# Cross attention of a fused transformer kernel: one chain piece and one set-up product a unit, identity turns on spare score tiles, a weight split moved forward

## The chip, the cores and the metric

The kernel runs on one core of a Trainium2 chip. A core has five engines with programs of their own: TensorE (PE, matrix products into PSUM), VectorE (DVE), ScalarE (ACT), GpSimd (POOL) and SyncE (SP, which issues DMAs). They meet at semaphores. The metric is device microseconds of one execution.

## What is computed

Two layers follow each other on x (2 x 1024 x 256) with a context of 2 x 77 x 256, all in float32. Shortened from the reference:

```python
def attention(x, ctx, Wq, Wkv, Wo, bo):          # 16 heads of 16, scale 64 ** -0.5
    q = x @ Wq
    k, v = split(ctx @ Wkv, 2)
    return batch_to_heads(softmax(q @ k.T * SCALE) @ v) @ Wo + bo

def geglu_ff(x):
    lin, gelu = split(x @ Wff1 + bff1, 2)
    return (lin * (gelu * sigmoid(1.702 * gelu))) @ Wff2 + bff2

# layer 0
x = attention(ln(x, 1), ln(x, 1), Wq1, Wkv1, Wo1, bo1) + x    # self attention
x = attention(ln(x, 2), context, Wq2, Wkv2, Wo2, bo2) + x     # cross attention, 77 keys
x = geglu_ff(ln(x, 3)) + x
# layer 1: one head of 256, keys and values from the context
Q, K, V = x @ Wq.T + bq, context @ Wk.T + bk, context @ Wv.T + bv
out = softmax(Q @ K.T / 16) @ V @ Wfc.T + bfc + x
return norm_w * out * rsqrt(mean(out * out) + 1e-8)
```

## The kernel before

The kernel is one launch, written engine by engine: five functions hold the five programs, and what an engine does next is fixed by the order in which its function emits instructions. Tables and generators keep the five orders in step. A generator (`chain`, `final_setup`, `norm_steps`) exists once for each engine that has a part in it; it emits a piece and yields, and `advance(generator, n)` calls for n pieces at the same place of every engine's program. `tick(n)` emits up to n steps of a layer norm's short DVE chain.

The tokens are 2048 rows, 16 tiles of 128, or 4 blocks of 512. The 32 (batch, head) pairs form 8 groups (G) of 4 heads. By stages of the span (us): 0 to 88 loads, LN1 and projections; 88 to 437 self attention; 437 to 555 cross attention; 555 to 715 the feed-forward; 715 to 743.5 layer 1's end.

**The cross stage** has 32 units, u = 4G + d, each a call of `cross_unit(G, d, pieces)` on PE, ACT and DVE, after a short stretch ahead of them that issues six score tiles (`S2_LEAD` = 6). On PE a unit holds: the transposed scores of two heads (`scores_t2`, L1034), which for d = 0 wait for the group's maxima by DMA (`load_max_2` on SP, L526 to L532); the score tile of the unit six ahead (`scores_2`, L1023), whose maxima DVE takes (`reduce_2`, L1764); the product with the values for half a group (`weigh_2`, L1043, in d = 0 and d = 2); the turn of a finished output (`turn_out_2`, L1054, in d = 1 and d = 3, read by DVE's `attended_2`, L1713 and L1719); and in d = 2 the turn of the next group's maxima (`turn_max_2`, L1061). ACT takes the exponentials of each unit (`exp_2`, L1379) and copies outputs (L1386).

**Chain pieces** ride on the units. `chain(0, 1)` finishes the second batch of self attention during units 0 to 7: out products (L901), residual adds on DVE (L1657), statistics, root and tokens of LN2 (L1531, L1509 to L1517, L1540), turns of the tokens (L713), and the projections to q2 (L727), each of which goes in two parts to DRAM and back as `load_q2`'s rows (SP, L459). `chain(1, 0)` does the same for the first batch of cross attention up to LN3's turns. `PIECES` (L303) says how many pieces each unit takes; half of them before the unit's other products, half after.

**Set-up products** (`final_setup`, PE at L843, read by DVE at L1738 to L1747) prepare layer 1: kT and vT (4 products, 128 x 154), g (2), cb (1) and vw (2, 256 wide, each with a bias product). Seven are taken ahead of the score tiles n named in `SETUP_TILES` (L306; tile n is issued in unit n - 6), into spare columns of the score banks (`SPARE`); the two of vw follow units (7, 0) and (7, 2) (`SETUPS`).

**POOL** clears buffers at the start, adds the bias rows to x (L621, for n = 0 at the start, for n = 1 as the adds of self attention come), issues the k2 loads (L649), takes maxima of later self attention groups (L663 to L667) and splits the feed-forward weights into a rounded part and a rest: wff2 (L628 and L630, during units 5 to 7, wff2_hi over the buffer of v1) and wff1 (L637, L639, after it).

**The end.** `x_high(0)` (ACT) and `x_low(0)` (DVE) split the first block for the feed-forward; they stand after units (7, 0) and (7, 1). In layer 1 the RMS root is 12 short DVE steps (`l1_root`), the sums of squares come from ACT (`l1_squares`); block 0 is scaled on ACT (`l1_scale`, L1460) and multiplied by the norm weight on POOL (L672), blocks 1, 3 and 2 on DVE (`l1_final`, L1860). SP sends the blocks out in the order 0, 1, 3, 2.

## Time and profile before

| | |
|---|---|
| median of 3 runs | 744.66 us (744.47 to 745.14) |
| the profiled execution | 745.36 us, its span 743.5 us |
| busy in the span | PE 90%, DVE 72%, ACT 65%, POOL 12% |
| mean granted clock of PE | 0.949 |
| self attention, 88 to 437 us | PE 94% busy |
| cross stage, 437 to 555 us | granted clock 0.50 to 1.00 |

All rows are of that one execution. A granted clock of 1.00 is 2.4 GHz, 0.50 is 1.2 GHz; a value between is a mean over a stretch that had both. A timeline row gives start and length in us, the engine, the line, the operation with what it writes and reads, the number of instructions that were drawn together, and in brackets the idle time of the engine before it with what ended it. Lengths of PE rows overlap a little with the next row's start; the distance of starts is the net time.

### The profile page before, as it was taken

The numbers are of one execution on the slowest core, as the hardware profiler recorded it, in microseconds if no ns is written. First come the engines' busy times: TensorE is split into PE (matmuls) and PEld (weight loads), VectorE is DVE, ScalarE is ACT, GpSimd is POOL, SyncE is SP. The second block draws the span as 40 slices with busy tenths as digits, with TensorE's granted clock in tenths as the row PEclk, the third lists the DMA queues.
The fourth block names the chain that finished last, engine by engine and source line by source line (L and its number), as shares of the span: only waits on it lengthen the run. The fifth ranks groups of instructions, "written<-read, shape, count | busy, mean of one in ns | idle before, by whom it ended". The sixth has DMA issues, their size and how long they took to land.

```text
span 743.5 us, 11151 instructions
## 1 busy us (share of the span) xinstructions
PE 670.9 (90%) x4072; PEld 321.4 (43%) x4072; DVE 534.5 (72%) x925; ACT 486.2 (65%) x845; POOL 92.8 (12%) x144
## 2 busy tenths in 40 slices
PE   4989799999999999999999888989989989999991
PEld 2644122222222222222224344344547878888881
DVE  6778999999999999999984538453753844343357
ACT  3542399999999999999998653444674223332374
POOL 2080800000000000000000201570000050000001
PEclk9999599999999999999999999865999999999996
DMA  9557450202020110101000031120000000000003
GB/s 305 195 178 240 100 185 5 69 1 71 1 72 2 44 30 1 30 2 30 1 2 1 29 89 27 55 69 24 2 2 1 0 1 1 1 1 1 1 0 113
DMA packets 35113, 36.87 MB, mean 50 GB/s; under 512 B 6132, under 2 KB 28276, under 8 KB 34804
## 3 DMA queue, kind: packets, MB, share of 16 engines
q1 hardware_dynamic: 33904, 35.87, 15.2%
q0 software_dynamic: 1024, 0.24, 0.3%
q8 instruction: 32, 0.52, 0.3%
q14 instruction: 21, 0.17, 0.1%
q10 hardware_dynamic: 132, 0.07, 0.0%
HBM read 23.09 MB, written 12.74 MB: 48 GB/s over the span
## 4 chain that ended last, share of the span: by engine, by line
PE 66%; DVE 18%; ACT 9%; issue 5%; DMA 1%; SPq 0%; DVEq 0%; ACTq 0%
PE ps L938 15%; PE ps L926 10%; DVE mm L1562 7%; PE ps L727 6%; ACT probs L1324 6%; PE ps L1127 4%; PE ps L1128 4%; PE ps L1129 4%; PE ps L760 4%; PE ps L713 3%; PE ps L1043 3%; PE ps L901 2%; PE ps L1143 2%; PE ps L1142 2%; PE ps L1144 2%
## 5 line engine op out<-in xcount | busy, mean ns | idle before, releaser
L1324 ACT ACTIVATE probs<-ps,unfit 128x512 f32<-128x512 f32 x512 | 311.7, 691 | 29.1 <-PE ps L926 24.6
L1562 DVE TENSOR_REDUCE mm<-ps 128x2 f32<-128x1024 f32 x256 | 299.5, 1219 | 14.4 <-PE ps L760 10.4
L926 PE MATMUL ps<-stack 50*128 50x512 f16 x512 | 147.2, 389 | 7.2 <-ACT probs L1324 1.2
L938 PE MATMUL ps<-probs,v 128*32 128x512 f32 x1024 | 137.6, 609 | 2.7 <-ACT outT L1329 2.7
L760 PE MATMUL ps<-stack 48*128 48x512 f16 x512 | 109.1, 392 | 12.6 <-DVE mm L1562 6.6
L926 PEld LDWEIGHTS ps<-stack 50*128 50x128 f16 x512 | 36.9, 93 | 172.9 <-ACT probs L1324 164.8
L1424 ACT ACTIVATE early<-ps,cols 128x512 f32<-128x512 f32 x32 | 22.1, 690 | 93.1 <-PE ps L1129 93.1
L1822 DVE SCALAR_TENSOR_TENSOR hid<-ps,cols,early 128x512 f32<-128x512 f32 x32 | 24.0, 750 | 74.3 <-PE ps L1129 74.3
L621 POOL TENSOR_TENSOR x<-x,rows 128x512 f32<-128x512 f32 x24 | 30.9, 1314 | 164.8 <-PE ps L1129 91.4
L1127 PE MATMUL ps<-x_hi,wff_hi 128*128 128x512 f32 x128 | 51.3, 401 | 0.1
L1379 ACT ACTIVATE probs<-ps,unfit 96x1024 f32<-96x1024 f32 x32 | 35.5, 1108 | 23.2 <-PE ps L1034 23.2
L1128 PE MATMUL ps<-x_lo,wff_hi 128*128 128x512 f32 x128 | 50.3, 393 | 0.0
L1129 PE MATMUL ps<-x_hi,wff_lo 128*128 128x512 f32 x128 | 50.2, 392 | 0.0
L760 PEld LDWEIGHTS ps<-stack 48*128 48x128 f16 x512 | 26.1, 94 | 54.3 <-DVE mm L1562 30.5
L713 PE MATMUL ps<-ident,tok 128*128 128x128 f32 x160 | 27.0, 313 | 18.2 <-DVE tok L1540 13.9
L663 POOL TENSOR_SCALAR mu<-mm 128x16 f32<-128x16 f32 x13 | 3.3, 254 | 286.9 <-DVE mm L1578 286.9
L938 PEld LDWEIGHTS ps<-probs,v 128*32 128x32 f32 x1024 | 20.6, 108 | 40.7 <-issue 30.8
L1142 PE MATMUL ps<-wff_hi,hid_hi 128*128 128x256 f32 x128 | 37.2, 290 | 0.0
L1143 PE MATMUL ps<-wff_lo,hid_hi 128*128 128x256 f32 x128 | 36.6, 286 | 0.0
L1144 PE MATMUL ps<-wff_hi,hid_lo 128*128 128x256 f32 x128 | 36.2, 283 | 0.0
L901 PE MATMUL ps<-wo,wkv 128*128 128x256 f32 x128 | 33.6, 398 | 2.2 <-DVE x L1657 1.6
L1764 DVE TENSOR_REDUCE mm<-ps 128x8 f32<-128x616 f32 x32 | 25.3, 790 | 11.5 <-PE ps L1023 11.2
(168 smaller groups left out, 863.8 us busy)
## 6 DMA issues: line engine op xcount, KB each, us to landing
v_groups<-early SPq DMA_DIRECT2D x8, 512.0 KB, 3.4
stack<-q_parts SPq DMA_DIRECT2D x64, 64.0 KB, 2.0
v<-v_groups SPq DMA_DIRECT2D x8, 512.0 KB, 4.1
x<-in_x SPq DMA_DIRECT2D x4, 512.0 KB, 7.6
q_parts<-probs SPq DMA_DIRECT2D x8, 256.0 KB, 3.8
k_parts<-probs SPq DMA_DIRECT2D x8, 256.0 KB, 2.5
stack<-k_parts SPq DMA_DIRECT2D x16, 128.0 KB, 2.5
stack<-q_parts SPq DMA_DIRECT2D x64, 32.0 KB, 1.9
```

Source lines behind the costliest of these rows:

```text
L713: mm_ = eng.transpose(ps[:, turn_bank(phase, blk, c), P * t:P * t + P], src, ident[:, :])
L760: mm_ = eng.matmul(ps[:, 2 * s_slot(G, j, i) + tile, :], qs[rows_i, slot, half, q, P * t:P * t + P], stack[rows_i, SLOTS + slot, q, BLK * ...
L926: eng.matmul(ps[:, st_bank(n), :], stack[rows_of(tile, KROWS), SLOTS + slot, q, P * kc:P * kc + P], qs[rows_of(tile, KROWS), slot, half, q ...
L938: mm_ = eng.matmul(ps[32 * h:32 * h + 32, PV, :], v1[:, G % 2, kc, 32 * h:32 * h + 32], probs[:, k % 2, h, :], start=(kc == 0), stop=(kc = ...
L1127: eng.matmul(ps[:, bank, :], wh, xh[:, c, :], start=(c == 0), stop=False)
L1128: eng.matmul(ps[:, bank, :], wh, xl[:, c, :], start=False, stop=False)
L1129: mm_ = eng.matmul(ps[:, bank, :], wl, xh[:, c, :], start=False, stop=(c == NC - 1))
L1142: eng.matmul(out, hh, w2h, start=(f == 0), stop=False)
L1143: eng.matmul(out, hh, w2l, start=False, stop=False)
L1144: mm_ = eng.matmul(out, hl, w2h, start=False, stop=(f == FC - 1))
L1324: eng.activation(probs[:, k % 2, HEADS[h], :], ps[:, st_bank(n), :], ACT.Exp, scale=unfit[:, 0:1]).then_inc(exp_done, 1)
L1562: eng.tensor_reduce(dst, ps[:, 2 * slot:2 * slot + 2, :], AX.X, ALU.max).then_inc(s_red, 1)
```

## The change

- `PIECES`: one piece for each of units 0 to 8, where before unit 0 took two (units 20 and 22 in the second chain); `chain(0, 1)` ends in unit 8 instead of unit 7. In the second chain LN3's turns come in units 29 and 31 instead of 27 and 29.
- `SETUP_TILES` is one run, tiles 14 to 24, so each of units 8 to 18 has a set-up product. The two of vw become four of 128 columns. `SETUPS` is gone.
- A score tile without a set-up product (tiles 0 to 13 and 25 to 31) gets an identity turn: a 128 x 128 transposition of the identity into the spare columns, read by nobody. The loop runs over `HT // 2`, which is 1.
- DVE takes a unit's attended output ahead of `tick(3)` and all pieces; before, three ticks and half of the pieces came first.
- The split of wff2 stands on POOL behind the k2 loads and ahead of the maxima, and wff2_hi lies over p1T; the memset of p1T is gone, and layer 1's product with the values reads 77 rows instead of 96.
- `x_high(0)` and `x_low(0)` stand two units later.
- Block 0 is finished by DVE: `l1_scale` and POOL's product are gone; one root serves blocks 1 to 3; the blocks go out in order.

```diff
-        wff2_hi, wff2_lo = over("wff2_hi", "v1", [P, FC, D], F32R), over("wff2_lo", "wff2", [P, FC, D], F32R)
+        wff2_lo = over("wff2_lo", "wff2", [P, FC, D], F32R)
...
+        wff2_hi = over("wff2_hi", "p1T", [P, FC, D], F32R)
...
-        PIECES = ((2, 1, 1, 1), (1, 1, 1, 1), (0, 0, 0, 0), (0, 0, 0, 0),
-                  (0, 0, 1, 1), (2, 1, 2, 1), (1, 1, 0, 1), (0, 1, 0, 0))
-
-        SETUP_TILES = (10, 14, 15, 17, 19, 21, 23)
-        SETUPS = {(7, 0): 1, (7, 2): 1}
+        PIECES = ((1, 1, 1, 1), (1, 1, 1, 1), (1, 0, 0, 0), (0, 0, 0, 0),
+                  (0, 0, 1, 1), (1, 1, 1, 1), (1, 1, 1, 1), (0, 1, 0, 1))
+
+        SETUP_TILES = range(14, 25)
...
-            for n, blk in enumerate((0, 1, BLOCKS - 1, 2)):
-                if n == 0:
-                    eng.wait_ge(l_out, TPB)
-                else:
-                    eng.wait_ge(l_last, TPB * n)
+            for blk in range(BLOCKS):
+                eng.wait_ge(l_last, TPB * (blk + 1))
...
-            alone(eng.memset(p1T[:, :, :], 0.0))
...
                 if n == 1:
-
-                    eng.wait_ge(w_in["wff"], 32)
-                    eng.wait_ge(pv_done, 16 * GROUPS)
-                    for f in range(0, FC, 2):
-                        hi, w = wff2_hi[:, f:f + 2, :], wff2[:, f:f + 2, :]
-                        eng.tensor_copy(hi, w).then_inc(w2_split, 1)
-                        eng.wait_ge(w2_split, f + 1)
-                        eng.tensor_tensor(wff2_lo[:, f:f + 2, :], w, hi.bitcast(F32), ALU.subtract).then_inc(w2_split, 1)
-                        eng.wait_ge(w2_split, f + 2)
...
+                    eng.wait_ge(w_in["wff"], 32)
+                    for f in range(0, FC, 2):
+                        hi, w = wff2_hi[:, f:f + 2, :], wff2[:, f:f + 2, :]
...
                 for b in range(B):
-                    setup(k, CTX, D, [(vT[:, c, cut[b]], wfcT[:, c, :]) for c in range(NC)]
-                          + [(ones[0:1, 0:CTX], rows[0:1, ROW_BFC, :])])
-                    k += 1
-                    yield
+                    for n in (slice(0, P), slice(P, D)):
+                        setup(k, CTX, P, [(vT[:, c, cut[b]], wfcT[:, c, n]) for c in range(NC)]
+                              + [(ones[0:1, 0:CTX], rows[0:1, ROW_BFC, n])])
+                        k += 1
+                        yield
...
                 if n in SETUP_TILES:
                     next(fillers)
+                else:
+                    for tile in range(HT // 2):
+                        eng.transpose(ps[:, tile, SPARE:SPARE + P], ident[:, :], ident[:, :])
...
-                    advance(fillers, SETUPS.get((G, d), 0))
...
-                    eng.matmul(ps[:, WIDE[t], 0:D], p1T[0:CTXP, blk, P * t:P * t + P],
-                               vw[0:CTXP, blk // 2, :], start=True, stop=True).then_inc(l_pv, 1)
+                    eng.matmul(ps[:, WIDE[t], 0:D], p1T[0:CTX, blk, P * t:P * t + P],
+                               vw[0:CTX, blk // 2, :], start=True, stop=True).then_inc(l_pv, 1)
...
-                    if (G, d) == (LAST, 0):
+                    if (G, d) == (LAST, 2):
                         x_high(0)
...
-            l1_scale(0)
...
                 attended(2 * GROUPS + 2 * G + half, MISC)
-                tick(3)
...
-                tick(3)
-                advance(pieces, PIECES[G][d] // 2)
                 if d == 1 and G >= 1:
                     attended_2(G - 1, 1)
                 if d == 3:
                     attended_2(G, 0)
-                advance(pieces, PIECES[G][d] - PIECES[G][d] // 2)
+                tick(3)
+                advance(pieces, PIECES[G][d])
...
-                    if (G, d) == (LAST, 1):
+                    if (G, d) == (LAST, 3):
                         x_low(0)
...
-            l1_root(1, 2)
-            l1_final(1, 2)
-            l1_root(2, BLOCKS)
-            l1_final(last, 3)
-            l1_final(2, 3)
+            l1_final(0, 1)
+            l1_root(1, BLOCKS)
+            for blk in range(1, BLOCKS):
+                l1_final(blk, 2)
```

How the tables move PE's instructions around units 7 to 10. Before (L1034 transposed scores, which open a unit, L1023 score tile, L1054 output turn, L727 projection, L843 set-up product, L1043 values), from unit 7's last projection on:

```order
L727 MATMUL ps<-xT,wq 128x512 x2
L1034 MATMUL ps<-stack,k 96x512 x2
L843 MATMUL ps<-ctxT,early 128x154 x2
L1023 MATMUL ps<-k,stack 128x78 x8
L1043 MATMUL ps<-probs,v 32x512 x4
L1034 MATMUL ps<-stack,k 96x512 x2
L843 MATMUL ps<-ctxT,early 128x154 x2
L1023 MATMUL ps<-k,stack 128x78 x8
L1054 MATMUL ps<-ident,outT 128x128 x4
L1034 MATMUL ps<-stack,k 96x512 x2
L1023 MATMUL ps<-k,stack 128x78 x8
```

The last projection stands at the end of unit 7, and unit 10 has no set-up product. The same place of the changed kernel, from unit 7's transposed scores on (L1025, L1014, L1045, L716, L831 and L1034 are the lines above in the same order; L1009 is the identity turn):

```order
L1025 MATMUL ps<-stack,k 96x512 x2
L1009 MATMUL ps<-ident 128x128
L1014 MATMUL ps<-k,stack 128x78 x8
L1045 MATMUL ps<-ident,outT 128x128 x4
L716 MATMUL ps<-xT,wq 128x512 x2
L1025 MATMUL ps<-stack,k 96x512 x2
L831 MATMUL ps<-ctxT,early 128x154 x2
L1014 MATMUL ps<-k,stack 128x78 x8
L1034 MATMUL ps<-probs,v 32x512 x4
L716 MATMUL ps<-xT,wq 128x512 x2
L1025 MATMUL ps<-stack,k 96x512 x2
L831 MATMUL ps<-ctxT,early 128x154 x2
```

The last projection has moved to the end of unit 8; the identity turn stands in unit 7, and from unit 8 on a set-up product stands in its place. At the program's end DVE's order of before, from the residual of the last block on, with one root for block 1 in the middle (L1848 residual, L1509 to L1517 root, L1860 final product):

```order
L1848 SCALAR_TENSOR_TENSOR x<-ps,r,x 128x256 x4
L1509 TENSOR_SCALAR ms<-ss 128x4
L1509 TENSOR_SCALAR half_ms<-ms 128x4
L1509 TENSOR_SCALAR rms<-ms 128x4
L1514 TENSOR_TENSOR ms<-rms 128x4
```

In the changed kernel the final products of block 0 follow that residual, and one root of 12 columns serves the other blocks:

```order
L1828 SCALAR_TENSOR_TENSOR x<-ps,r,x 128x256 x4
L1840 SCALAR_TENSOR_TENSOR x<-x,rms,rows 128x256 x4
L1492 TENSOR_SCALAR ms<-ss 128x12
L1492 TENSOR_SCALAR half_ms<-ms 128x12
L1492 TENSOR_SCALAR rms<-ms 128x12
```

DVE takes over block 0's product, and the root that stood between two finals stands ahead of three.

## Rows read from the trace of the kernel before

**Rows 1.** The page: granted clock in 40 slices; issues, KB each, us to landing.

```profile
PEclk9999599999999999999999999865999999999996
...
stack<-q_parts SPq DMA_DIRECT2D x64, 32.0 KB, 1.9
```

**Rows 2.** Cross stage by stretches: busy us (count) by engine, clock, DMA.

```profile
450.70:485.10 34.40, 30.02 (x189) 14.11 (x188) 22.63 (x72) 17.37 (x22) 12.74 (x12) 0.85 0.13 38
485.10:495.20 10.10, 8.02 (x59) 4.08 (x55) 4.97 (x10) 4.66 (x6) 7.79 (x9) 0.74 0.37 107
495.20:520.20 25.00, 23.41 (x139) 11.37 (x139) 10.32 (x23) 11.10 (x14) 6.84 (x8) 0.50 0.09 26
520.20:544.90 24.70, 21.71 (x179) 12.56 (x178) 19.94 (x70) 14.75 (x19) 0.00 (x0) 0.99 0.01 2
544.90:555.20 10.30, 9.68 (x62) 4.08 (x61) 5.39 (x15) 8.44 (x11) 0.00 (x0) 1.00 0.01 2
```

**Rows 3.** The same columns, windows of 5 us.

```profile
455.00:460.00 5.00, 2.58 (x22) 0.80 (x20) 4.80 (x17) 1.50 (x3) 2.34 (x2) 0.93 0.00 0
460.00:465.00 5.00, 5.00 (x30) 2.99 (x26) 3.80 (x16) 3.15 (x4) 0.29 (x1) 0.73 0.01 3
465.00:470.00 5.00, 5.00 (x38) 2.04 (x37) 3.05 (x9) 2.69 (x4) 1.37 (x1) 1.00 0.16 56
```

**Rows 4.** Timeline of PE: start, length, line, tiles [idle before <-releaser].

```profile
458.09 0.32 PE L1023 MATMUL ps<-k,stack 48*128 48x78 f16 x8 [2.15 <-DVE mm L1764]
...
472.58 1.06 PE L713 MATMUL ps<-ident,tok 128*128 128x128 f32 x5 [0.75 <-DVE tok L1540]
...
474.70 1.94 PE L1043 MATMUL ps<-probs,v 96*32 96x512 f32 x8
476.56 3.54 PE L727 MATMUL ps<-xT,wq 128*128 128x512 f32 x4
...
481.02 1.88 PE L727 MATMUL ps<-xT,wq 128*128 128x512 f32 x4
...
483.18 0.79 PE L843 MATMUL ps<-ctxT,early 128*128 128x154 f32 x4
...
489.86 0.23 PE L1061 MATMUL ps<-identh,mpart 128*96 128x128 f16 x1 [1.74 <-DVE tok L1719]
...
492.48 1.39 PE L843 MATMUL ps<-ctxT,early 128*128 128x154 f32 x4
...
503.39 0.31 PE L1061 MATMUL ps<-identh,mpart 128*96 128x128 f16 x1 [1.21 <-DVE tok L1719]
...
516.18 0.31 PE L1061 MATMUL ps<-identh,mpart 128*96 128x128 f16 x1 [0.39 <-DVE tok L1719]
...
518.29 1.97 PE L713 MATMUL ps<-ident,tok 128*128 128x128 f32 x8
```

**Rows 5.** Timeline of SP's queue.

```profile
484.86 5.89 SPq L459 DMA_DIRECT2D stack<-q_parts  x12
490.80 1.28 SPq L531 DMA_DIRECT2D stack<-mT  x2
```

**Rows 6.** Timeline of ACT, end of the cross stage.

```profile
544.54 1.45 ACT L1230 ACTIVATE xT<-ps,cols 128x512 f32<-128x512 f32 x2 [0.19 <-PE ps L713]
```

**Rows 7.** Timeline of POOL: first maxima, last step of the wff2 split.

```profile
139.51 0.26 POOL L663 TENSOR_SCALAR mu<-mm 128x16 f32<-128x16 f32 x1 [47.09 <-DVE mm L1578]
...
480.59 1.27 POOL L630 TENSOR_TENSOR wff_lo<-wff,wff_hi 128x512 fp32r<-128x512 f32 x1
```

**Rows 8.** Timeline of DVE beside POOL's split of wff1.

```profile
487.91 1.18 DVE L1570 SCALAR_TENSOR_TENSOR mpart<-mm,mpart 128x32 f16<-128x32 f32 x1
...
489.63 0.79 DVE L1764 TENSOR_REDUCE mm<-ps 128x8 f32<-128x616 f32 x1
```

**Rows 9.** Timeline of ACT and DVE, the tail.

```profile
727.51 1.69 ACT L1460 ACTIVATE x<-x,rms 128x256 f32<-128x256 f32 x4
...
736.90 3.26 DVE L1860 SCALAR_TENSOR_TENSOR x<-x,rms,rows 128x256 f32<-128x256 f32 x8
```

More of the change, by code:

```diff
@@ L667, in _ @@
                         eng.tensor_tensor(lo, m.rearrange("p (t n) -> p t n", t=HT), hi, ALU.subtract).then_inc(m_parts, 1)
-            for i in range(TPB):
-                eng.wait_ge(l_scaled, i + 1)
-                eng.tensor_tensor(x[:, i, :], x[:, i, :], rows[:, ROW_W, :], ALU.mult).then_inc(l_out, 1)
         @block.tensor
@@ L837, in setup @@
                 else:
[L838 to L839 removed]
+                    out = ps[0:m, k % 2, SPARE:SPARE + n]
                     if k >= SETUP_1 + 2:
@@ L1454, in l1_squares @@
                     eng.activation(sq[:, :], x[:, n, :], ACT.Square, accum_out=ss1[:, blk, t:t + 1]).then_inc(l_sq, 1)
-            def l1_scale(blk):
-                eng.wait_ge(l_root, blk + 1)
-                for t in range(TPB):
-                    y = x[:, TPB * blk + t, :]
-                    eng.activation(y, y, ACT.Copy, scale=rms[:, blk, t:t + 1]).then_inc(l_scaled, 1)
             last = BLOCKS - 1
```

26 lines of the change are left out of this document (12 added, 14 removed).

## The prediction

> **What bounds the kernel now.** I first read the slices of the page: the granted clock of TensorE (PE) is full nearly everywhere, and the one long dip lies about two thirds of the way through the span [rows 1]. That is the cross attention, 437 to 555 us, where nearly all edits lie. Next comes a table of that stage by stretches [rows 2]; the reader is to see two things. From 495.2 to 520.2 (units 12 to 18 of 32) PE is busy 23.41 of 25.00 us at a clock of 0.50, the lower of its two levels (1.2 of 2.4 GHz): each product there takes about twice its time. From 450.7 to 485.1 (units 0 to 8) PE is busy 30.02 of 34.40 us at 0.85: waits, and what they do to the clock. A 5 us window says who is late: in 455 to 460 VectorE (DVE) is busy 4.80 of 5, PE 2.58 [rows 3].
>
> Then PE's timeline [rows 4]. PE waits 2.15 us before 458.09, 0.75 before 472.58 and 1.74 before 489.86. The clock of 460 to 465 is 0.73 [rows 3], and after the second and third wait products take double time: the projection at 476.56 takes 3.54 us, the same one at 481.02 1.88; the setup product at 492.48 1.39, the one at 483.18 0.79. After 489.86 the clock comes back only at 520.2, right behind the eight LN3 turns at 518.29 [rows 2, 4], though a setup product stood in every second unit before that. So a long wait is paid twice here, and what counts is where the changed program waits.
>
> **Units 0 to 8.** One chain piece per unit, where before two bursts came. The DVE work itself (adds, statistics, root, tokens of LN2) stays, and DVE was nearly full at 455 to 460 [rows 3]; so I anchor at PE's turns at 472.58, which waited for the last LN2 token from DVE [rows 4]. From there to the end of the last projection (481.02 + 1.88 = 482.90) is 10.3 us before. In it the projection at 476.56 loses 1.66 us to the half clock, the weighing at 474.70 (1.94) about half of its time, 0.9, small ones some 0.4: 3.0 together [rows 4]. After the change the same products follow the turns, plus one setup (0.73 net) and an identity turn, less a turn of maxima (0.2). Eight turns of this size at 518.29 take 1.97 us at half clock [rows 4], 0.25 each, so an identity turn costs some 0.12 at full clock. I take the token as late as before, plus 0.4 for the six identity turns of the stretch ahead (six times 0.12 is 0.7, some of it beside waits); the spread pieces give PE several short waits in place of the 2.15, and I take it that the clock holds. The end of the last projection is then 472.6 + 0.4 + 10.3 - 3.0 + 0.7 = 481.0, and unit 9 starts there, 4.1 before the 485.1 of now. Bounds: DVE's idle time in 460 to 470, 1.2 and 1.95 us [rows 3], could come off the token (477.9); or the fall at 474 stays (484.0).
>
> **Units 9 to 11, and a new wait.** SP's queue takes the q2 loads of the last projection in order, and behind them the maxima of unit 12's group. In the run of before twelve loads stand from 484.86, the maxima's two issues at 490.80 [rows 5], 7.9 us after the last projection's end, and the second lands 0.64 + 1.9 later (1.9 is the landing of a 32 KB load in the same queue [rows 1], a stand-in). So unit 12 can't start before the last projection's end plus 10.4. Before, this was hidden (493.3 against a start at 495.2). Now units 9 to 11 hold some 6.5 us of PE work at full clock (four small products of each kind, three setups, one weighing): PE waits about 3.9 us, to 491.4. The turn into unit 10's maxima, which waited 1.74 before 489.86, no longer decides: its DVE work, the attended output, now goes ahead of the ticks. A wait twice the 1.74 that cost the clock before will, I take it, cost it again.
>
> The identity turns are no help there: units 8 to 18 have a setup each, so none of the 21 turns stands in them, and in the other units a turn stands behind the waits for loads and reductions, so it runs when PE works and not when PE idles. It is one turn for each score tile, not two.
>
> **Units 12 to 18.** Before: 25.0 us at 0.50. Added: setups in units 12, 14, 16, 18, at the half-clock price 1.33 net (1.39 less overlap [rows 4]): +5.3. The four 128-wide halves of vw take the last four places; each ends with a bias product, and I put it 0.25 over a 154-wide setup (estimated, between 0 and 0.6): +1.0. Taken off: the waits before 503.39 (1.21) and 516.18 (0.39) [rows 4], since the setup runs where PE waited and DVE's attended output comes earlier: -1.6. So 29.7, if the clock stays at 0.50 as it did over 490 to 520 with half as many setups; unit 19 starts at 491.4 + 29.7 = 521.1, 0.9 later than before.
>
> At 518.29 eight 128x128 turns take 1.97 us at half clock, and the stretch from 520.2 has 0.99 [rows 2, 4]. The Trainium skill, "TensorE: Matmul & The Clock Gate", Part 4, says of transpose mode that the full clock "doesn't engage" for it, since it doesn't count as busy in the same way. By that rule the identity turns could not hold a clock anywhere, and the rise would have to be credited to the weighing before it; the trace speaks against the rule in its strict form, since weighings alone, one in every second unit from 490 on, had not raised it. For the sum both come to the same here, because no identity turn stands where the clock is low.
>
> **The rest.** Units 19 to 27 (24.70 us, PE 21.71 [rows 2]): LN3's turns leave unit 27 (-1.0), seven identity turns come (+0.8), DVE is spread: -0.4, between -1 and +0.8. Units 28 to the feed-forward's start (10.30 us): ScalarE (ACT) sets the pace, with 8.44 busy [rows 2]. The two LN copies of 1.45 at 544.54 [rows 6] leave the head of this stretch, and two setups with their bias (1.6 each) leave PE: -0.7; but x_high and x_low of block 0 come two units later, close ahead of the first product that needs them: 0 to +1 if that is too tight. Feed-forward: nothing changes in 555 to 715.
>
> The wff2 split (four pairs of cast and subtraction, the last ending at 481.86 [rows 7]) moves into self attention, behind POOL's k2 loads and ahead of its maxima. Four pairs take some 8 us, and POOL's first maxima are at 139.51 after 47.09 idle [rows 7], so nobody waits for POOL. DVE can be stretched: a step on 128x32 took 1.18 us at 487.91, beside POOL's subtraction; but there DVE mostly reduces from PSUM, and such a reduction took 0.79 at 489.63 beside the same POOL work [rows 8]. So 0 to +1, I take +0.2, with the dropped 1.8 us memset of p1T at nothing, as it lies in the start, behind other POOL work and ahead of bias adds that nobody waits for: -0.5 to +0.5.
>
> Tail: the scale of block 0 (1.69 us of ACT at 727.51) and POOL's product behind it go [rows 9]. Squares end 1.5 earlier, at 732.4; DVE does final(0) in the wait, one root of 2.4, and twelve finals of 0.41: 732.4 + 2.4 + 4.9 = 739.7, against 736.90 + 3.26 = 740.16 [rows 9]: -0.4.
>
> **Sum**, against the profiled execution's 745.36 us (span 743.5, and 1.9 around it): units 0 to 18 +0.9 (prefix, gain, new wait and setups all in it), 19 to 27 -0.4, 28 on -0.7, split +0.2, tail -0.4: -0.4, so 745.0. That execution lay 0.7 above the median of the runs, 744.66; against the median I forecast 744.3. The sum's own bounds: 3.1 lower and 3.0 higher for the last projection's end, and some 1.5 for the rest, not all at once: 741.5 to 747.
>
> **The rivals.** *The clock comes back in units 12 to 18, or does not fall* (0.17). With a setup in every unit dense 128x128 work is more frequent than before; and if the maxima came sooner there would be no fall. For it: eight turns in a row did lift the clock at 520. Against: the densest neighbourhood, turn-out beside setup, stood there before and lifted nothing, with PE busy 23.41 of 25 us [rows 2]. At full clock the seven units hold some 16.5 us of PE work, 13 less than 29.7; about 1 would go to ACT and DVE: 744.3 - 12 = 732; part of the way 735 to 741.
>
> *The fall at 474 stays* (0.30), slower. PE can do units 0 to 6 in some 17 us, and the tokens come some 4 us after that: if this is one wait in unit 5 or 6 and not several short ones, the clock falls as after the 2.15, and the last projection ends at 484.0; everything behind it, the maxima and unit 12 too, moves by 3.0, and the 21 turns (2.5 us at full clock) run with less to hide them: 744.3 + 3.0 + 0.5 = 747.8. It decides from a single wait of about 0.7 us, as at 472.58, on. A token up to 3 us late gives the same.
>
> That the change doesn't do what it says is in the forecast itself: the turns keep no clock.
>
> **How the numbers follow.** Forecast 0.53, rivals 0.17 and 0.30. A measurement can tell some 0.2%, 1.5 us, from no change. Of the forecast's 0.53, whose own range is 741.5 to 747, 0.17 lies under 743.2, 0.24 within, 0.12 over 746.2. Of the slower rival 0.26 lies over and 0.04 within. So faster 0.34, same 0.28, slower 0.38. Cases of both signs hold most of the chance; the range goes from 735, which leaves out most of the first rival, to 749.
>
> **What would show it.** Right: the clock holds at 470 to 480; the last projection ends near 481; one PE wait of 3 to 4 us before unit 12's transposed scores, on a DMA; 0.50 from there to about 521; the feed-forward starts near 555. Wrong: 0.90 or more in 495 to 515; or the last projection after 483; or a wait before the first feed-forward product.

## The result

The changed kernel takes 751.25 us in the median of six runs (748.53 to 754.21), the kernel before 744.57 in the six beside it (739.15 to 745.14): ratio 1.0122, with an interval of 1.0086 to 1.0158. The forecast was 744.3 with a range up to 749.0; the time lies above it. Executions of one kernel differ by several us here, by the waits in which PE's clock happens to fall; a ratio leaves out runs more than 1.5% above the fastest of their kernel, so it flatters a kernel whose clock falls in some runs only, while medians and ranges are of all runs.

The profiled execution of the changed kernel took 754.21 us (span 752.4) and is the slowest of the six; 8.9 us of span are to be explained against the 743.5 of before. The table by stretches, with the columns of [rows 2], cut at the starts of units 0, 9, 12, 19, 28 and of the feed-forward:

```profile
437.00:452.80 15.80, 14.07 (x101) 9.51 (x99) 8.65 (x19) 3.82 (x8) 0.00 (x0) 0.78 0.26 79
452.80:485.20 32.40, 28.90 (x194) 13.73 (x193) 22.72 (x71) 17.19 (x22) 5.27 (x4) 0.95 0.12 40
485.20:496.60 11.40, 6.48 (x62) 3.74 (x61) 5.46 (x13) 4.66 (x6) 6.82 (x8) 1.00 0.28 82
496.60:527.10 30.50, 30.50 (x160) 15.07 (x160) 10.05 (x24) 11.21 (x14) 7.79 (x9) 0.50 0.09 26
527.10:550.30 23.20, 22.67 (x176) 12.52 (x175) 17.56 (x56) 14.15 (x18) 0.00 (x0) 0.99 0.01 2
550.30:562.40 12.10, 9.76 (x57) 4.18 (x56) 7.12 (x26) 9.15 (x11) 0.00 (x0) 0.82 0.00 1
```

Against [rows 2], and with the forecast beside it:

| stretch | before | after | difference | forecast |
|---|---|---|---|---|
| 437 to unit 0 | 13.7 | 15.8 | +2.1 | +0.4 |
| units 0 to 8 | 34.4 | 32.4 | -2.0 | -4.5 |
| units 9 to 11, with the wait | 10.1 | 11.4 | +1.3 | +0.3 |
| units 12 to 18 | 25.0 | 30.5 | +5.5 | +4.7 |
| units 19 to 27 | 24.7 | 23.2 | -1.5 | -0.4 |
| unit 28 to the feed-forward | 10.3 | 12.1 | +1.8 | -0.7 |
| feed-forward to layer 1's first root | 169.1 | 171.0 | +1.9 | 0 |
| from there to the end | 19.3 | 19.0 | -0.3 | -0.4 |

The rows that decide, from PE's timeline of the changed kernel (columns as in [rows 4]; L889 out product, L702 turn, L1025 transposed scores, L831 set-up, L1034 values, L1117 feed-forward):

```profile
441.63 0.33 PE L1009 MATMUL ps<-ident 128*128 128x128 f32 x1 [1.29 <-DMA stack<-q_parts]
...
444.84 3.78 PE L889 MATMUL ps<-wo,wkv 128*128 128x256 f32 x8
...
473.83 0.88 PE L702 MATMUL ps<-ident,tok 128*128 128x128 f32 x3 [0.65 <-DVE tok L1523]
475.65 0.90 PE L702 MATMUL ps<-ident,tok 128*128 128x128 f32 x5 [0.94 <-DVE tok L1523]
...
491.46 0.66 PE L1045 MATMUL ps<-ident,outT 128*128 128x128 f32 x4
496.58 0.65 PE L1025 MATMUL ps<-stack,k 50*96 50x512 f16 x2 [4.46 <-DMA stack<-mT]
497.15 1.39 PE L831 MATMUL ps<-kT,early 128*128 128x154 f32 x4
...
558.44 2.21 PE L702 MATMUL ps<-ident,tok 128*128 128x128 f32 x8 [1.22 <-DVE tok L1523]
560.58 1.94 PE L1034 MATMUL ps<-probs,v 96*32 96x512 f32 x8
562.44 0.80 PE L1117 MATMUL ps<-x_hi,wff_hi 128*128 128x512 f32 x1
```

The wait before unit 12 is there, on the DMA of the maxima, with 4.46 us; behind it every product is at half clock (the set-up takes 1.39 as in [rows 4]) until unit 18's turns. Two smaller things are new: the out products ahead of unit 0 run at half clock (eight in 3.78 us; in the profile of before the same eight, at 444.01, took 2.77), and at the end PE waits 1.22 us for LN3's tokens, after which the value product and the first feed-forward products run at half clock too (1.94 and 0.80). SP's queue shows the first wait's reason, as in [rows 5]:

```profile
482.58 4.60 SPq L440 DMA_DIRECT2D q_parts<-stack  x2
487.23 6.71 SPq L456 DMA_DIRECT2D stack<-q_parts  x12
493.99 1.28 SPq L528 DMA_DIRECT2D stack<-mT  x2
```

DVE's timeline shows the second one's (L1696 and L1702 are an attended output, L1523 LN3's tokens):

```profile
557.26 0.26 DVE L1696 RECIPROCAL rec<-ps 128x16 f32<-128x16 f32 x1 [2.33 <-PE ps L1045]
557.55 0.42 DVE L1702 TENSOR_TENSOR tok<-ps,rec 128x256 f32<-128x256 f32 x1
557.89 1.37 DVE L1523 TENSOR_SCALAR tok<-x,mv,rstd 128x256 f32<-128x256 f32 x4
```

The tokens need nothing that isn't done at 554.9, but they stand behind the attended output of unit 31, which waits for PE's turn.

### The profile page after: what moved, and what is told of

Read it like the earlier page. It is cut to its first block, busy times and chain, and to the rows that moved or that the text cites. A ratio compares the mean times of both kernels' runs of the same rounds, so it can differ in the third digit from the quotient of the medians.

```text
span 752.4 us, 11202 instructions
## 1 busy us (share of the span) xinstructions
PE 680.6 (90%) x4105; PEld 327.8 (44%) x4105; DVE 534.4 (71%) x919; ACT 484.2 (64%) x841; POOL 88.1 (12%) x139
## 4 chain that ended last, share of the span: by engine, by line
PE 67%; DVE 15%; ACT 10%; issue 5%; DMA 1%; SPq 1%; DVEq 0%; ACTq 0%
PE ps L926 15%; PE ps L914 10%; DVE mm L1545 7%; PE ps L716 6%; ACT probs L1314 5%; PE ps L1117 4%; PE ps L1118 4%; PE ps L749 4%; PE ps L1119 4%; PE ps L889 3%; PE ps L702 3%; PE ps L1034 2%; PE ps L1134 2%; PE ps L1132 2%; PE ps L1133 2%
## 5 line engine op out<-in xcount | busy, mean ns | idle before, releaser
L1545 DVE TENSOR_REDUCE mm<-ps 128x2 f32<-128x1024 f32 x256 | 299.5, 1220 | 14.1 <-PE ps L749 10.1
L1117 PE MATMUL ps<-x_hi,wff_hi 128*128 128x512 f32 x128 | 52.1, 407 | 0.1
L614 POOL TENSOR_TENSOR x<-x,rows 128x512 f32<-128x512 f32 x24 | 30.9, 1310 | 173.8 <-PE ps L1119 97.5
L749 PEld LDWEIGHTS ps<-stack 48*128 48x128 f16 x512 | 26.1, 94 | 54.7 <-DVE mm L1545 30.8
L702 PE MATMUL ps<-ident,tok 128*128 128x128 f32 x160 | 28.0, 317 | 19.0 <-DVE tok L1523 15.4
L889 PE MATMUL ps<-wo,wkv 128*128 128x256 f32 x128 | 34.5, 407 | 1.2 <-DVE x L1640 1.1
```

Source lines behind the costliest of these rows:

```text
L749: mm_ = eng.matmul(ps[:, 2 * s_slot(G, j, i) + tile, :], qs[rows_i, slot, half, q, P * t:P * t + P], stack[rows_i, SLOTS + slot, q, BLK * ...
L889: mm_ = eng.matmul(ps[:, out_bank(k), 0:D], attT[i // TPB][:, c, P * t:P * t + P], w[:, c, :], start=(c == 0), stop=(c == NC - 1))
L1117: eng.matmul(ps[:, bank, :], wh, xh[:, c, :], start=(c == 0), stop=False)
L1545: eng.tensor_reduce(dst, ps[:, 2 * slot:2 * slot + 2, :], AX.X, ALU.max).then_inc(s_red, 1)
```

## The experiments

All kernels below are the changed one with the edit shown, unless "before" is said.

**1. The queue.** Group 3's maxima are issued by ScalarE, right behind its own copy.

```diff
             load_q2(5, (1,))
-            load_max_2(3)
...
                 eng.activation(mT[...], ps[...], ACT.Copy).then_inc(m_copied, 1)
+                if G == 3:
+                    eng.wait_ge(m_copied, 2 * GROUPS + G + 1)
+                    for tile in range(HT):
+                        eng.dma_start(stack[...], mT[...]).then_inc(m2_in[G % 4], 16)
```

> The changed kernel, with one difference: the two loads of the maxima of group 3 (unit 12) are issued by ScalarE right after its copy in unit 10, not by SP behind twelve q2 loads. Theory of the queue: the 4.46 us wait ahead of unit 12 (496.58 in the changed kernel) is SP's order; it shrinks to under 1 us, the clock stays at 1.00, units 12 to 18 take some 17 us and not 30.5, and the time falls by 14 to 18 us, to 733 to 737. Rival of the clock: PE's waits in these units (the q2 loads of group 4's second half land some 8 us after the last projection, too) or its light products bring the clock down anyway; then only the 4 us of the wait come back, 747.

Measured: 736.61 us (732.09 to 747.08, four runs), ratio to before 0.9893 (0.9844 to 0.9943). Three runs lie at 732 to 738; the fourth, 747.08, has the time that the rival named and a mean granted clock of 0.954, against 0.970 to 0.979 in the three. The stretches of units 9 to 11, 12 to 18, and the first rows of unit 12:

```profile
479.80:487.30 7.50, 6.57 (x60) 3.73 (x60) 4.84 (x12) 4.66 (x6) 3.10 (x4) 1.00 0.31 86
487.30:507.20 19.90, 17.52 (x160) 9.35 (x160) 11.24 (x27) 10.63 (x14) 11.52 (x13) 1.00 0.19 54
```

```profile
487.31 0.42 PE L1024 MATMUL ps<-stack,k 50*96 50x512 f16 x2 [0.43 <-ACT probs L1374]
488.19 0.79 PE L830 MATMUL ps<-kT,early 128*128 128x154 f32 x4 [0.46 <-DMA stack<-q_parts]
```

The 11.4 us became 7.5, and 30.5 became 19.9 at a clock of 1.00: 14.5 us in the stretches behind the edit, as the theory of the queue said (its 17 us for seven units was 3 too low). The seven units hold the same 160 recorded products in both kernels, so light products alone did not bring the clock down here.

**2. Filling the wait.** Identity turns, or plain products of the identity, ahead of the wait before unit 12. The two tell apart whether turns count.

```diff
+                if (G, d) == (3, 0):
+                    eng.wait_ge(su_done, SETUP_1 + 4)
+                    eng.wait_ge(s2_red, 18)
+                    for _ in range(33):         # or 11 times eng.matmul(..., ident, ident)
+                        eng.transpose(ps[:, 0, SPARE:SPARE + P], ident[:, :], ident[:, :])
                 if d == 0:
                     eng.wait_ge(m2_in[G % 4], 16 * HT * (G // 4 + 1))
```

> The changed kernel with 33 identity turns more, ahead of unit 12's wait for the maxima, so that PE is busy there instead of idle (33 times 0.12 us at full clock). Theory that any PE work, turns too, holds the clock: 1.00 in 495 to 520, units 12 to 18 in some 20 us as with the early maxima, some 10 us less: 740 to 742. Rival, that turns don't count as work for the clock: it falls at the same place, the turns run at 0.25 each and delay unit 12 by up to 4 us: 751 to 755.

> The same place filled with 11 products of the identity with itself (128x128, float32, no transposition), some 4 us of PE work as well. Theory that the idle time alone drops the clock: 1.00 in 495 to 520 and 740 to 742, whatever the turns do. Rival, that the light products of units 9 to 11 bring it down: the clock falls to 0.50 by 500 all the same, 750 to 753.

Measured: 740.93 (735.55 to 749.48, ratio 0.9964, 0.9929 to 1.0000) with turns, 740.01 (735.54 to 749.94, ratio 0.9945, 0.9912 to 0.9979) with products: some 10 us less than the changed kernel, by either. The turns' profile, windows and PE (this execution took 749.32 us, the second slowest of the ten):

```profile
490.00:495.00 5.00, 4.26 (x36) 3.83 (x37) 0.89 (x3) 0.01 (x1) 4.84 (x6) 1.00 0.34 82
495.00:500.00 5.00, 4.77 (x44) 2.75 (x44) 2.72 (x5) 3.49 (x4) 4.76 (x6) 1.00 0.24 59
500.00:505.00 5.00, 3.53 (x23) 1.14 (x22) 2.59 (x6) 1.51 (x4) 2.32 (x3) 0.69 0.03 7
```

```profile
490.45 3.79 PE L1025 MATMUL ps<-ident 128*128 128x128 f32 x33 [0.69 <-DVE mm L1752]
494.53 0.42 PE L1030 MATMUL ps<-stack,k 50*96 50x512 f16 x2 [0.29 <-DMA stack<-mT]
...
501.88 0.26 PE L1057 MATMUL ps<-identh,mpart 128*96 128x128 f16 x1 [1.47 <-DVE tok L1707]
```

33 turns took 3.79 us at full clock, unit 12 began when its maxima had landed, as without them, and the clock stayed at 1.00 through it. In this execution the clock then fell two units on, behind a wait of 1.47 us for DVE in unit 14. The 11 products (each drawn as two) took 2.69 us and left PE idle for 1.06; there the clock held through unit 14 as well, and units 12 to 18 took 19.2 us at 1.00:

```profile
487.62 2.69 PE L1025 MATMUL ps<-ident 128*128 128x128 f32 x22 [0.68 <-DVE mm L1752]
491.37 0.42 PE L1030 MATMUL ps<-stack,k 50*96 50x512 f16 x2 [1.06 <-DMA stack<-mT]
...
498.37 0.23 PE L1057 MATMUL ps<-identh,mpart 128*96 128x128 f16 x1 [1.13 <-DVE tok L1707]
```

So turns did hold the clock where they stood in idle time: it fell in every profile that has the whole wait before unit 12 (4.3 to 4.8 us in five kernels), and in neither with a fill. The Trainium skill ("TensorE: Matmul & The Clock Gate", Part 4) says of transpose mode that the full clock "doesn't engage" for it; these 3.79 us at 1.00 speak against that sentence.

**3. The 21 turns of the change**, taken out:

```diff
-                else:
-                    for tile in range(HT // 2):
-                        eng.transpose(ps[:, tile, SPARE:SPARE + P], ident[:, :], ident[:, :])
```

> The changed kernel without its 21 identity turns. Theory that they are only load: 21 turns of 0.13 to 0.35 us, some beside waits, so 1.5 to 3 us less, about 749; the stretch ahead of unit 0 gets back to the 13.7 us of before (15.8 with the turns), since the clock there comes back sooner. Rival, that they hold the clock: without them the windows of units 0 to 8 and 19 to 27 show more time at 0.50, and the time rises by 2 us or more, over 753.

Measured: 748.02 (747.34 to 751.32), ratio 1.0081 (1.0051 to 1.0110). Three us less in the median than with them, with overlapping intervals, so the size is not sure. Units 19 to 27 took 22.1 us and not 23.2: there the turns are load. The stretch ahead of unit 0 did not get back to the 13.7 us expected; it took 14.8, with the clock low again ahead of unit 0. In units 1 and 2 the turns are not load alone: the waits for DVE there are 0.93 and 0.88 us without them and 0.64 and 0.62 with them. In the ten profiles that have these turns the clock held in units 2 and 3; in two of the three without them (both kernels of experiment 6 that leave out all 21) it fell there.

**4. Set-ups as far apart as before**:

```diff
-        SETUP_TILES = range(14, 25)
+        SETUP_TILES = (10, 14, 15, 17, 19, 21, 23, 25, 27, 29, 31)
```

> The changed kernel with its eleven set-up products on tiles 10, 14, 15, 17, 19, 21, 23, 25, 27, 29 and 31, as far apart as before, and identity turns on all other tiles. Theory: a set-up product costs 1.33 us at half clock in units 12 to 18 and 0.73 at full clock; three of those seven units keep one, four get a turn of 0.4, the four halves of vw go behind the clock's return: units 12 to 18 take some 27 us in place of 30.5, units 19 on some 2.5 more at full clock, so 1 to 2 us less in all, about 750. Rival: dense set-ups are what brings the clock back or keeps it; then the low clock lasts longer, and the time rises.

Measured: 749.67 (739.19 to 756.40), ratio 1.0024 (0.9969 to 1.0079). Units 12 to 18 took 26.2 us, units 19 to 27 26.0: -4.3 and +2.8, close to the prices of the sum (1.33 at half clock, 0.7 and less at full). Units 12 to 18 ran at 0.50 in both: dense set-ups neither raised the clock nor kept it.

**5. LN3's tokens.** First, the pieces of the second chain and x_high, x_low where they were:

```diff
-                  (0, 0, 1, 1), (1, 1, 1, 1), (1, 1, 1, 1), (0, 1, 0, 1))
+                  (0, 0, 1, 1), (2, 1, 2, 1), (1, 1, 0, 1), (0, 1, 0, 0))
...
-                    if (G, d) == (LAST, 2):
+                    if (G, d) == (LAST, 0):
                         x_high(0)
...
-                    if (G, d) == (LAST, 3):
+                    if (G, d) == (LAST, 1):
                         x_low(0)
```

> The changed kernel with the second half of PIECES and the places of x_high(0) and x_low(0) as they were before: LN3's turns in units 27 and 29. Theory: the wait of 1.22 us for LN3's last tokens at 558.44 goes, the clock doesn't fall there, and units 28 up to the feed-forward take some 9.5 us in place of 12.1, with the first feed-forward products at full clock: 3 to 4 us less, about 748. Rival: the DVE work is only moved ahead, units 20 to 27 get longer by as much (they shrank by 1.5 us in the change), and the time moves by less than 1.5 us.

Measured: 756.05 (755.01 to 757.09), ratio 1.0175 (1.0143 to 1.0207). The theory fell: the wait moved with its cause, from unit 28 to the feed-forward took 12.8 us, and units 19 to 27 got longer, as the rival had it (26.1 us in place of 23.2). PE and DVE there:

```profile
555.26 2.21 PE L702 MATMUL ps<-ident,tok 128*128 128x128 f32 x8 [1.22 <-DVE tok L1523]
```

```profile
554.07 0.26 DVE L1696 RECIPROCAL rec<-ps 128x16 f32<-128x16 f32 x1 [3.10 <-PE ps L1045]
```

DVE again sat before an attended output (3.10 us) with the tokens behind it. So the second try left the places and turned DVE's order in the last group:

```diff
+                if G == LAST:
+                    tick(3)
+                    advance(pieces, PIECES[G][d])
                 if d == 1 and G >= 1:
                     attended_2(G - 1, 1)
                 if d == 3:
                     attended_2(G, 0)
-                tick(3)
-                advance(pieces, PIECES[G][d])
+                if G < LAST:
+                    tick(3)
+                    advance(pieces, PIECES[G][d])
```

> The changed kernel; in the last group (units 28 to 31) DVE takes ticks and chain pieces ahead of the attended output again, in the other groups as in the changed kernel. Theory of the order: LN3's last tokens stand on DVE behind an attended output that itself waits 2.33 us for PE's turn, so PE waits 1.22 for them and the clock falls; with the order turned round units 28 up to the feed-forward take some 9.5 to 10.5 us in place of 12.1 and the feed-forward starts at full clock: 2 to 4 us less, 747 to 749. Rival: the root of LN3 ends too late anyway (ticks up to 554.76 in the changed kernel), the wait stays within 0.5 us, and the time is the same.

Measured: 747.51 (743.19 to 751.63), ratio 1.0063 (1.0026 to 1.0099). From unit 28 to the feed-forward 9.2 us in place of 12.1; the turns no longer wait, and the first feed-forward product is at full clock (0.80 before):

```profile
558.69 1.04 PE L702 MATMUL ps<-ident,tok 128*128 128x128 f32 x8
560.15 1.06 PE L1034 MATMUL ps<-probs,v 96*32 96x512 f32 x8 [0.42 <-ACT probs L1369]
561.14 0.50 PE L1117 MATMUL ps<-x_hi,wff_hi 128*128 128x512 f32 x1
```

Each of the five kernels with this order that follow shows 9.2 us there.

**6. Together**, the edits of experiment 1 and of the second try of 5, without and with the 21 turns:

> The changed kernel with three edits at once: the maxima of group 3 issued by ScalarE, no identity turns, and ticks and pieces ahead of the attended output in the last group. If the three causes are separate they add up: 736.6 for the first alone, 3 less without turns, 2 to 4 less for the last group: 729 to 732. Rival: the turns did carry the clock where it was high, and without them it falls in units 12 to 18 once more; then 740 or more.

> The changed kernel with the maxima of group 3 issued by ScalarE, and ticks and pieces ahead of the attended output in the last group; the 21 identity turns stay. With separate causes: 736.6 less 3.7 for the last group, 732 to 734. Against the same kernel without turns (735 in the median of 4) it tells whether the turns, where the clock is high, cost their 3 us (then this one is 2 to 3 us slower) or pay for themselves by fewer falls (then it is level or faster).

Measured: without turns 735.15 (728.43 to 744.32, ratio 0.9873, 0.9784 to 0.9962), with turns 742.69 in the median but 729.11 at best (to 750.15, ratio 0.9858, 0.9793 to 0.9923). Without turns two runs lie in the range expected or just under it (731.03 and 728.43) and two near the rival's (739.26 and 744.32). The ratios are level, so on the turns where the clock is high this is inconclusive; the spread is the news. What was left looked like falls by chance, so two kernels put turns ahead of waits instead. The first has, on top of experiments 1, 3 and the second edit of 5:

```diff
+                if (G, m) == (0, 2):                # score tile 2, ahead of the wait for q2's rows
+                    eng.wait_ge(s2_red, 2)
+                    for _ in range(9):
+                        eng.transpose(ps[:, 0, SPARE:SPARE + P], ident[:, :], ident[:, :])
...
+                    if (n, blk) == (0, 3):          # ahead of LN2's last turns
+                        eng.wait_ge(s2_red, 13)
+                        for _ in range(10):
+                            eng.transpose(ps[:, 0, SPARE:SPARE + P], ident[:, :], ident[:, :])
```

> The changed kernel with early maxima, the order of the last group, none of the 21 identity turns, and identity turns at two other places instead, ahead of waits and not behind them: 9 ahead of the wait for the q2 rows in the stretch before unit 0 (1.29 us at 441.63) and 10 ahead of the wait for LN2's last tokens (0.65 and 0.94 us at 473.83). Theory that idle time drops the clock and turns inside it hold it: no window under 0.95 in 437 to 500, and the runs spread less: 728 to 732. Rival: the falls at these two places come from elsewhere (light products), the clock falls there in some runs all the same, 733 to 737.

Measured: 732.40 (728.04 to 737.87, ratio 0.9859, 0.9809 to 0.9909). In the profile no window between 437 and 450 or between 470 and 490 lay under 1.00, but 450 to 465 did (down to 0.50), so the theory of this kernel held only where its fills stood; and the clock fell once more in unit 14, after 1.19 us. Then with a fill there too, and the change's turns back on the first 14 tiles:

```diff
+                elif n < 14:
+                    eng.transpose(ps[:, 0, SPARE:SPARE + P], ident[:, :], ident[:, :])
...
             def turn_max_2(G):
+                if G == 4:
+                    eng.wait_ge(s2_red, 21)
+                    for _ in range(5):
+                        eng.transpose(ps[:, 0, SPARE:SPARE + P], ident[:, :], ident[:, :])
```

> The changed kernel with early maxima, the order of the last group and turns ahead of waits (9 and 10 as in the kernel with two fills, and 5 more ahead of unit 14's turn of maxima, where PE waits 1.2 us on DVE); of the 21 identity turns of the change only the 14 up to unit 7 stay, in front of which the kernels without turns showed a fall near 455 us. Theory that a fall needs idle time and turns shorten it: the clock stays at 1.00 from 437 to 555 in the profile, the fastest runs lie at 728 to 730, and the slowest under 735. Rival: falls still come by chance in waits of 1 us, and the runs spread over 728 to 738 as before.

Measured: 738.99 (729.11 to 744.01, ratio 0.9902, 0.9858 to 0.9946): the rival's spread. The fill had to wait for DVE's reduction itself, so it came too late. PE, and DVE's step (L1569) that was late:

```profile
495.47 1.33 PE L1058 MATMUL ps<-ident 128*128 128x128 f32 x5 [1.97 <-DVE mm L1763]
```

```profile
492.64 1.22 DVE L1569 SCALAR_TENSOR_TENSOR mpart<-mm,mpart 128x32 f16<-128x32 f32 x1
```

**7. POOL beside DVE.** That step is the one of [rows 8], and POOL subtracted in its wff1 split from 492.55 on. The split was cut into four parts that start behind units 10, 14, 18 and 22, and the fill of unit 14 taken out again:

```diff
                     for f in range(FC):
                         lo, w, hi = (v[:, :, :, f, :] for v in (wff1_lo, wff1_v, wff1_hi))
+                        eng.wait_ge(st_full, 64 * GROUPS + 11 + 4 * (f // 2))
```

> The changed kernel with early maxima, the order of the last group, turns up to unit 7 and the two fills of 9 and 10, and POOL's split of wff1 in four parts after units 10, 14, 18 and 22. In the same kernel with one piece and a fill at unit 14 DVE's step took 1.22 us at 492.64, PE waited 1.97 us in unit 14 and the clock fell in the profile and in most runs (738 to 744, two at 729). Theory of the stretched step: with the split out of the way of unit 13's maxima the wait is under 0.8 us, the clock holds, and nearly all runs lie at 727 to 731. Rival: the falls are a matter of the light products of these units; then the spread stays, 729 to 741.

Measured: 729.29 (five runs from 728.26 to 729.41, one at 740.62), ratio to before 0.9825 (0.9789 to 0.9860). This is 14 us better than the kernel before and 22 better than the changed one. DVE's step takes 0.19, PE waits 0.47, and units 12 to 18 take 19.4 us at 1.00 (L623 is POOL's subtraction):

```profile
494.21 0.19 DVE L1566 SCALAR_TENSOR_TENSOR mpart<-mm,mpart 128x32 f16<-128x32 f32 x1
```

```profile
494.22 1.31 POOL L623 TENSOR_TENSOR wff_lo<-wff,wff_hi 128x512 fp32r<-128x512 f32 x1
```

```profile
495.18 0.23 PE L1059 MATMUL ps<-identh,mpart 128*96 128x128 f16 x1 [0.47 <-DVE tok L1715]
```

```profile
488.30:507.70 19.40, 17.55 (x160) 9.36 (x160) 10.69 (x26) 10.62 (x14) 8.06 (x9) 1.00 0.20 55
```

The step was not moved away from POOL's work: it now came 0.01 us ahead of a subtraction in place of 0.09 us behind one. Nor is the split alone shown to be the cause of the gain over the 738.99, since the fill of unit 14 went with it. Kernels without the split reach the same times in their best runs (729.11 with early maxima, the order and all turns; 728.04 with two fills); what is new is that five of six lie there, against two of twelve in the kernel just before. And a late step does not always cost the clock: in the kernel filled with 11 products it took 1.22 us too, PE waited the 1.13 shown in experiment 2, and units 12 to 18 stayed at 1.00:

```profile
496.38 1.22 DVE L1558 SCALAR_TENSOR_TENSOR mpart<-mm,mpart 128x32 f16<-128x32 f32 x1
```

**8. The same on the kernel before.** Early maxima alone, the split alone, both:

> The kernel before, with the two loads of group 3's maxima issued by ScalarE after its copy in unit 10. Theory: in the kernel before the queue is no bound (unit 12 at 495.22, PE busy up to it), and what drops its clock is the 1.74 us wait for DVE ahead of unit 10's maxima; so nothing changes, 743 within 2 us. Rival: the early maxima help there too (by more than 4 us), and then the place of unit 12 alone doesn't tell the two kernels apart.

> The kernel before, with POOL's split of wff1 cut into four parts, which start after units 10, 14, 18 and 22 (before: in one piece from 487.09 to 502.4). Theory of the stretched step: what delays unit 10's maxima in the kernel before is DVE's 128x32 step beside POOL's subtraction (1.18 us in place of 0.19); without it PE waits some 0.8 us there and not 1.74, the clock holds in most runs, and units 12 to 18 take 15 to 17 us in place of 25: 733 to 737. Rival: the remaining wait, or unit 12's maxima (landing near 493), drops the clock all the same: 743 within 2 us.

> The kernel before with both: POOL's split of wff1 in four parts, and group 3's maxima issued by ScalarE. Theory that both waits matter, one behind the other: if the split alone does not hold the clock, this does, 731 to 736. Rival, one wait only: no better than the better of the two alone (739.85 for the early maxima).

Measured: 739.85 (ratio 0.9965, 0.9933 to 0.9997), 741.26 (0.9988, 0.9956 to 1.0020) and 742.14 (0.9958, 0.9920 to 0.9996). Early maxima left units 12 to 18 at 25.0 us in the profile, as expected, though the median lies under the 741 to 745 expected; what that execution gained lies ahead of the edit: 10.7 and 31.2 us up to unit 0 and for units 0 to 8, where the profile of before has 13.7 and 34.4, on the same program. The split alone fell short of its theory and gave its rival's time: DVE's step shrank, but PE's wait for unit 10's maxima only from 1.74 to 1.15, with 0.34 just before it, and the clock fell:

```profile
483.94 0.32 PE L1024 MATMUL ps<-k,stack 48*128 48x78 f16 x8 [0.34 <-DVE mm L1765]
485.41 0.28 PE L1062 MATMUL ps<-identh,mpart 128*96 128x128 f16 x1 [1.15 <-DVE tok L1720]
```

With both, one run of ten came to 732.77, the others lie from 739.51 to 744.29: no better than the better of the two alone, as the rival had it. In the kernel before unit 10 has no set-up product, and PE is through before DVE's reduction, split and attended output are. In the changed kernel a set-up stands there, and PE doesn't wait. How much of that is the set-up shows in experiment 4, whose unit 10 has a turn in its place:

```profile
484.12 0.23 PE L1052 MATMUL ps<-identh,mpart 128*96 128x128 f16 x1 [0.52 <-DVE tok L1702]
```

Of the 1.74 us of before, 0.52 was left for the set-up to cover. The greater part went otherwise: POOL's wff1 split starts only after DVE's step there (484.59 against 483.15), DVE takes the attended output ahead of ticks and pieces, and the turn fills a little; these weren't tried apart on the changed kernel. The 729 us were reached on the changed kernel, not on the one before.

## Why the prediction was wrong

The sum had the span 0.4 us shorter, and the profile has it 8.9 longer. Of these 9.3 us 4.2 arose up to the last projection, 1.8 in the new wait and units 12 to 18, and 4.4 from unit 28 through the feed-forward; units 19 to 27 gave 1.1 back. The profiled execution is itself 3 us over the median.

**The new wait: right in place, a little small.** Predicted 3.9 us on the maxima's DMA, measured 4.46; the end of the last projection to unit 12 took 11.3 us and not 10.4, since the stores and q2 loads took 4.60 and 6.71 us in SP's queue against 3.17 and 5.89 before. The prediction took the clock's fall behind it as sure; it fell.

**Units 12 to 18: right, 0.8 too small.** 30.5 against 29.7, PE busy all the time. The halves of vw were mis-sized: each took 1.7 us to the next product at half clock (1.06 and 0.64 with its bias product), 0.4 over a 154-wide set-up and not 0.25.

**The end of the last projection: the largest miss, and the step that failed.** It was to come at 481.0, and came at 485.2: 1.7 us of that arose ahead of unit 0 and 2.5 in units 0 to 8, which were to take 29.9 us and took 32.4. The step is the gain of 3.0 us from "I take it that the clock holds". It sets the one profile of before, where the clock fell at 474, against a changed kernel without falls. The runs show that this fall comes and goes on one and the same program. Four profiled kernels have the program of before up to unit 8 (before itself and experiment 8): the clock fell behind LN2's turns in one, the one that the prediction read, with 34.4 us for units 0 to 8, and held in three, with 31.2 to 31.4. Seven have the changed program up to there, with the same two waits of 0.65 and 0.94 us ahead of LN2's turns: it fell in three (32.4, 33.6 and 33.7) and held in four, each with 30.9. A kernel with early maxima of either program:

```profile
447.70:478.90 31.20, 26.80 (x189) 13.39 (x188) 22.67 (x72) 17.18 (x22) 12.76 (x12) 0.95 0.14 42
```

```profile
471.70 0.76 PE L701 MATMUL ps<-ident,tok 128*128 128x128 f32 x5 [0.94 <-DVE tok L1528]
```

The first is units 0 to 8 on the program of before; the second is the changed program's turns at full clock, behind the wait after which they took 0.90 above. So where the clock held behind those turns in both, the change gained some 0.4 us there, not 4.5. It did remove the wait of 2.15 us: the clock fell behind it in all four profiles of before, and in unit 2 or 3 of none of the seven. Ahead of unit 0 chance weighs as much: 11.9 to 15.8 us on the changed program, 10.7 to 13.7 on that of before. What is not chance is 1.0 us: LN2's last turns start 22.85 us behind unit 0 (452.80 to 475.65, and so with early maxima) in place of 21.9, where the prediction took the token "as late as before". The slower rival had the mechanism, a fall at LN2's turns, but not its rule: "a single wait of about 0.7 us" doesn't decide it, since the same waits dropped the clock in three profiles of seven. The likeliest time should have carried a price for falls on both sides.

**Unit 28 to the feed-forward: the wrong sign, and not a rival.** The prediction put 0 to +1 on x_high and x_low and saw no wait for the tokens. I took DVE's new order as a gain for unit 10 and didn't follow it to the last group, where the attended output waits for PE and the last tokens stand behind it. My text named who waits for DVE, but not what DVE itself then waits for. Cost: 2.5 us against the forecast; turning the order round brought the stretch to 9.2 us.

**The feed-forward: put at nothing, and lost 1.9 us.** Its first six products lost 1.2 us to the half clock, by their starts (562.44 to 565.05 against six times 0.23). The rest was not tried apart; the stall of the feed-forward near 602 us, for the second batch's LN3 tokens, is there in both kernels, with the clock at 0.83 over 600 to 620 in this one and 0.91 over the 20 us around it (591.6 to 611.6) in the one before. This loss is chance in part too: with early maxima the wait of 1.22 us is the same, but the first product took 0.50, and from there to the end the kernel took 188.0 us, against 190.0 here and 188.3 before.

**The turns: right in the main.** No turn stood in the long idle stretch, and taking all of them away made the kernel 3 us faster at the median, with overlapping intervals; the sum had them at 0.4 ahead of unit 0 and 0.8 in units 19 to 27, where 1.1 was measured. That they also shorten the waits of units 1 and 2, where the clock then held, the prediction didn't see. The rule weighed beside them did not hold in these runs: 33 turns in the idle time held the clock.

**Units 19 to 27, split and tail: right.** -1.5 against -0.4 (just outside its bounds of -1 to +0.8), the tail -0.3 against -0.4. The moved split ran from 103.46 to 111.5 us, beside DVE's reductions from PSUM, and self attention stayed as long as it was: its last turns of tokens start at 436.51 us, before at 436.46.

**The rival that the clock comes back** (732 us) did not come by itself. It came when the wait was removed: the first experiment's best run is 732.09.

## What to carry to other kernels

When a change makes one stretch faster, look for the transfer that used to land behind it: here a chain through SP's queue, hidden before, became the wait that set the clock for the next 30 us. Work meant to hold a clock has to stand in the time when the engine would idle; where the engine works anyway it is only load. A term that is read off one execution, here a fall of the clock, needs a second one before it is booked as a gain. And where an order is turned on one engine, follow it to the program's end, where an operation that waits may stand before one that is waited for.

## What the runs showed of the hardware

Identity transpositions did for PE's clock what plain products did: 33 of them in 3.79 us of otherwise idle time left it at 1.00, and 11 plain products (2.69 us, then 1.06 us idle) did the same. The same waits dropped the clock in some executions and not in others: those of 0.65 and 0.94 us ahead of LN2's turns in three profiles of seven. Waits of about 1.2 us did either too. The wait of unit 14 with early maxima (the value product behind it at full clock), and with two fills (at half):

```profile
494.98 0.23 PE L1051 MATMUL ps<-identh,mpart 128*96 128x128 f16 x1 [1.26 <-DVE tok L1707]
495.14 1.06 PE L1033 MATMUL ps<-probs,v 96*32 96x512 f32 x8
```

```profile
495.13 0.31 PE L1056 MATMUL ps<-identh,mpart 128*96 128x128 f16 x1 [1.19 <-DVE tok L1712]
495.37 1.94 PE L1038 MATMUL ps<-probs,v 96*32 96x512 f32 x8
```

Nor do token turns alone bring it back, as I had taken it: in the kernel before with both edits it rose by 490.8 us, behind a set-up product, an output turn and a value product, and unit 12 ran at full clock. PE's rows there:

```profile
485.38 1.39 PE L843 MATMUL ps<-ctxT,early 128*128 128x154 f32 x4
...
488.98 1.88 PE L1043 MATMUL ps<-probs,v 96*32 96x512 f32 x8
490.79 0.42 PE L1034 MATMUL ps<-stack,k 50*96 50x512 f16 x2
491.14 0.79 PE L843 MATMUL ps<-kT,early 128*128 128x154 f32 x4
```

What sets it off stays open. A DVE step on 128x32 elements in SBUF took 1.22 us when POOL's subtraction had begun 0.09 us before it (492.64 against 492.55), and ended 0.04 us behind it; it took 0.19 when it began 0.01 us ahead of the subtraction, which then took 1.31 us in place of 1.27. In the same way it waited out a cast (0.53 us with early maxima, ending 0.04 us behind the cast). In the two kernels compared the following seven units took 29.8 and 19.4 us, but the step alone did not decide that, as the kernel with 11 products shows.
